# The first value of a reciprocal root moves from an integer trick on VectorE to logarithm and exponential on ScalarE, and a scaling changes its place in VectorE's order

## The chip, the cores and the metric

The kernel runs on one core of one Trainium2 chip. The metric is device time in microseconds of one execution; several executions are timed, and one more is recorded by the profiler.

## The reference, cut to what matters

The program has two attention layers and a feed-forward layer with low-rank adapters, all in float32. The change touches the second attention layer: 8 sequences of 128 tokens, 32 query heads that share 8 key/value heads of 128 numbers, and a paged cache of 512 earlier keys and values for each sequence. Queries and new keys are normalised by the root of their mean square before the rotation.

```python
def _rmsnorm(t, w):
    var = jnp.mean(t * t, axis=-1, keepdims=True)
    return t * jax.lax.rsqrt(var + EPS) * w
...
q = _rmsnorm(q, q_norm_w)
k = _rmsnorm(k, k_norm_w)
...
q = _rope(q, pos)
k = _rope(k, pos)
...
k_all = jnp.concatenate([kc, k], axis=1)
v_all = jnp.concatenate([vc, v], axis=1)
...
scores = jnp.einsum('bqhd,bkhd->bhqk', q, k_all) * SCALE
scores = jnp.where(valid[:, None, None, :], scores, -1e+30)
probs = jax.nn.softmax(scores, axis=-1)
o = jnp.einsum('bhqk,bkhd->bqhd', probs, v_all)
```

The weights `q_norm_w` and `k_norm_w` are folded into the tables of the rotation. For each group of heads there are five roots per token: one for each of four query heads and one for the new key.

## The kernel before, in words

The second layer is a loop over 64 groups (`GROUPS`); a group is one key/value head with its four query heads, for one sequence. Every engine runs its own program, whose order is written out by hand, and the engines wait for each other by semaphores (`wait_ge` on a count; `since` is the same wait, left out when the count is zero). An engine takes its instructions in order: one that waits holds all that stand behind it. Each float32 operand of a matrix product is split into a high part, written by ACT as a copy, and a low part, which DVE or POOL makes by subtraction; a product is then three matmuls (high by high, high by low, low by high).

In group i TensorE first makes the scores of its four heads (`scores2`, L1504 to L1506), with the last chunk of the previous group's product with V between the second and the third head. Then it projects the next group's query, key and value (`proj`, L1461 to L1463 and L1324 to L1326), transposes the first two of five chunks of the normalised rows P (`p2T`, L1516), multiplies the previous group's result by the output weight (`wo2`), transposes the next query (`q2T`, L1478), and goes on in turn with transposes and products with V (`pv`, L1529 to L1531). Between the third and the fourth product stands the transpose of the next group's new key (`new_kT`, L1486).

Around the change, for the next group i + 1:

- ACT squares the four queries and the new key and sums each (`squares`, L1156 and L1160), and copies V's high part (L1163). Then it copies the high parts of P's chunks (`pT2_high`, L1202) and of the transposed query (`q2T_high`, L1173).
- DVE multiplies the query by the rotation's tables (`rope_q`, L881 and L883), makes V's low part (L857), and then the first value of the root (`rstd_guess`, L863 to L871): mean square plus a small constant, the integer shift and the magic number, and the mean times -0.5. Then it multiplies the new key by its tables (`rope_k`, L889 and L890) and makes the low parts of P's chunks 0 and 1 (`pT2_low`, L928), Q's low part (`q2T_low`, L900), chunk 2, the scaling of the new key by its root (`scale_k`, L895), and chunks 3 and 4. The new key's low part (L904) and the sum over heads (`accumulate`, L942) follow.
- POOL adds the two halves of the rotation for the query (L640), does one Newton step of four small instructions (L616, L619, L622, L626), adds the halves for the new key (L645), does two more steps, and writes the roots of the four heads times the score scale (L635). Before this part it multiplies the rows of P by their inverse sums (`norm2`, L672) and splits the cached keys (L667); behind it stand a low part of a weight (`split_weight`, L610, in most groups), a gather of cached key pages, and V's low part (L661).

TensorE's `new_kT` waits for `scale_k`, its fourth product with V for the low part of chunk 3, the second head's scores for `accumulate` of the group before the last one and for all low parts of P, and the first head's second half for the new key's low part. For group 0 the same work stands at the end of the first layer's loop (`n == STEPS + 4` and `STEPS + 7`); behind it, in DVE's order, come the last residual of the first layer and its transposes, for which the second layer waits.

Of the kernel before, what the change touches and what calls it, by code (L numbers as in the profile page):

```python
# [9 lines left out]
I32 = mybir.dt.int32  # L10
ALU = mybir.AluOpType
# [3 lines left out]
P = 128  # L15
# [37 lines left out]
RSQRT_MAGIC = 0x5F3759DF  # L53

def build_program(nc, I, out):

    ctx = ExitStack()
    with ctx:
# [110 lines left out]
        nr_i = s2("nr_i", [P, R2 + 1], I32)  # L169
# [348 lines left out]
        def pool_program(e):  # L518
# [93 lines left out]
            def newton(i, steps):  # L612
                if 0 in steps:
                    e.wait_ge(ev("dv_guess"), 2 * (i + 1))
                for n in steps:
                    e.tensor_tensor(nr_t[:, :], rstd[:, :], rstd[:, :], ALU.mult).then_inc(ev("po_nr"), 1)  # L616
                    done["nr"] += 1
                    e.wait_ge(ev("po_nr"), done["nr"])
                    e.tensor_tensor(nr_t[:, :], nr_t[:, :], nr_x[:, :], ALU.mult).then_inc(ev("po_nr"), 1)  # L619
                    done["nr"] += 1  # L620
                    e.wait_ge(ev("po_nr"), done["nr"])
                    e.tensor_scalar(out=nr_t[:, :], in0=nr_t[:, :], scalar1=1.5, scalar2=None, op0=ALU.add)\  # L622
                        .then_inc(ev("po_nr"), 1)
                    done["nr"] += 1
                    e.wait_ge(ev("po_nr"), done["nr"])
                    step = e.tensor_tensor(rstd[:, :], nr_t[:, :], rstd[:, :], ALU.mult)  # L626
                    if n < 2:
                        step.then_inc(ev("po_nr"), 1)
                        done["nr"] += 1
                        e.wait_ge(ev("po_nr"), done["nr"])  # L630
                    else:
                        step.then_inc(ev("po_rstd"), 1)
                        e.wait_ge(ev("po_rstd"), 2 * i + 1)
                        since(e, "dv_s2", 4 * (i - 1))
                        e.tensor_scalar(out=q_nscale[i % 2][:, :], in0=rstd[:, 0:R2], scalar1=-SCALE2, scalar2=None,  # L635
                                        op0=ALU.mult).then_inc(ev("po_rstd"), 1)
# [51 lines left out]
            for n in range(TICKS):  # L688
# [19 lines left out]
                if n == STEPS + 4:  # L708
                    rope_q(0)
                    newton(0, (0,))  # L710
                    rope_k(0)
                    newton(0, (1, 2))
# [3 lines left out]
            for i in range(GROUPS):  # L716
                for h in range(R2):
                    norm2(i, h)
                if i + 1 < GROUPS:
                    cached_kT_low(i + 1)  # L720
                    rope_q(i + 1)
                    newton(i + 1, (0,))
                    rope_k(i + 1)
                    newton(i + 1, (1, 2))
# [15 lines left out]
        def vector_program(e):  # L740
# [119 lines left out]
            def rstd_guess(i):  # L860
                e.wait_ge(ev("ac_sq"), 5 * (i + 1))
                since(e, "po_rstd", 2 * i)
                e.tensor_scalar(out=nr_x[:, :], in0=ssq[:, :], scalar1=1.0 / HD2, scalar2=EPS,  # L863
                                op0=ALU.mult, op1=ALU.add).then_inc(ev("dv_nr_x"), 1)
                e.wait_ge(ev("dv_nr_x"), i + 1)
                link(e.tensor_scalar(out=nr_i[:, :], in0=nr_x[:, :].bitcast(I32), scalar1=1, scalar2=None,
                                     op0=ALU.logical_shift_right), "nr")
                since(e, "dv_k_scale", i)
                e.tensor_scalar(out=rstd[:, :].bitcast(I32), in0=nr_i[:, :], scalar1=-1.0,
                                scalar2=float(RSQRT_MAGIC), op0=ALU.mult, op1=ALU.add).then_inc(ev("dv_guess"), 1)  # L870
                e.tensor_scalar(out=nr_x[:, :], in0=nr_x[:, :], scalar1=-0.5, scalar2=None, op0=ALU.mult)\  # L871
                    .then_inc(ev("dv_guess"), 1)

# [18 lines left out]
            def scale_k(i):  # L892
                e.wait_ge(ev("po_rstd"), 2 * i + 1)
                e.wait_ge(ev("po_rope"), 2 * (i + 1))
                e.tensor_scalar(out=qk[:, R2, :, :], in0=qk[:, R2, :, :], scalar1=rstd[:, R2:R2 + 1], scalar2=None,  # L895
                                op0=ALU.mult).then_inc(ev("dv_k_scale"), 1)
# [86 lines left out]
            for n in range(TICKS):  # L983
# [24 lines left out]
                if n == STEPS + 4:  # L1008
                    rope_q(0)
                    new_v_low(0)  # L1010
                    rstd_guess(0)
                    rope_k(0)
# [6 lines left out]
            for i in range(GROUPS):  # L1019
# [13 lines left out]
                if nxt:  # L1033
                    rope_q(i + 1)
                    new_v_low(i + 1)
                    rstd_guess(i + 1)
# [9 lines left out]
                if nxt:  # L1046
                    q2T_low(i + 1)
                pT2_low(i, 2)
                if nxt:
                    scale_k(i + 1)  # L1050
# [15 lines left out]
        def scalar_program(e):  # L1066
# [80 lines left out]
            def sines():  # L1147
                e.wait_ge(ev("po_ang"), 1)
                e.activation(sin, ang, ACT.Sin).then_inc(ev("ac_sin"), 1)
                e.activation(cos, ang, ACT.Sin, scale=0.5).then_inc(ev("ac_sin"), 1)  # L1150

            def squares(i):
                since(e, "dv_nr_x", i)
# [9 lines left out]
                e.activation(VN_h[i % 2][:, :], b5[:, HD2:2 * HD2], ACT.Copy).then_inc(ev("ac_vn"), 1)  # L1163

# [79 lines left out]
            for n in range(TICKS):  # L1244
# [30 lines left out]
                if n == STEPS + 4:  # L1275
                    squares(0)
                if n == STEPS + 7:
# [6 lines left out]
            for i in range(GROUPS):  # L1284
# [10 lines left out]
                else:  # L1295
                    ffn_T_high(0)
                pT2_high(i, 0)
                pT2_high(i, 1)
# [466 lines left out]
```

## Time and profile before

| | |
|---|---|
| median of 3 runs | 1423.77 us (1423.73 to 1425.53) |
| profiled execution | 1422.82 us |
| its span, first to last instruction | 1420.9 us |
| mean granted TensorE clock | 0.978 |
| busy: TensorE, DVE, POOL, ACT | 93%, 69%, 71%, 62% |

The second layer's groups run from about 265 us to 1369 us of the span, at some 17.2 us each. In the rows, the first number is the start in us from the beginning of the span and the second the duration of one instruction, or of several merged ones; a bracket at the end of a row gives the idle time of the engine just before it and what ended it. Instructions that follow at once overlap a little, so their starts are closer together than their durations are long.

### The profile page before, as it was taken

How to read it: one execution, taken by the hardware profiler on the slowest of the kernel's cores; microseconds unless marked ns; L12 is line 12 of the kernel's file. 1: busy time of each engine (PE TensorE's matmuls, PEld its weight loads, DVE VectorE, ACT ScalarE, POOL GpSimd, SP SyncE). 2: the span in 40 equal slices, each digit the busy share in tenths (PEclk: the TensorE clock that was granted, in tenths of full speed). 3: DMA queues.
4: the chain of work that ended last, by engine and by line, in shares of the span. 5: the costliest groups of instructions: out<-in, count | busy, mean ns of one | idle time of the engine just before them, and what ended most of it. 6: DMA issues, size and time to landing. Idle time of an engine off the chain costs nothing.

```text
span 1420.9 us, 29450 instructions
## 1 busy us (share of the span) xinstructions
PE 1327.3 (93%) x7824; PEld 1133.5 (80%) x7824; DVE 981.1 (69%) x2655; ACT 877.6 (62%) x2581; POOL 1010.9 (71%) x1522
## 2 busy tenths in 40 slices
PE   4688987699999999999999999999999999999998
PEld 3566765588888888888888888888888888888876
DVE  5356673577777777777777777777777777777742
ACT  3468777466666666666666666666666666655531
POOL 1595414588788878887788788878877887778820
PEclk9898998899999999999999999999999999999999
DMA  6757764244224522442343234323442343232123
GB/s 217 192 147 201 199 152 115 51 127 127 75 61 127 135 62 81 131 105 62 90 128 99 60 92 127 99 67 92 134 102 61 100 137 80 61 70 62 37 40 104
DMA packets 244486, 149.54 MB, mean 105 GB/s; under 512 B 159963, under 2 KB 206427, under 8 KB 243299
## 3 DMA queue, kind: packets, MB, share of 16 engines
q1 hardware_dynamic: 239714, 130.90, 35.7%
q0 software_dynamic: 4608, 16.78, 3.6%
q8 instruction: 65, 1.06, 0.3%
q14 instruction: 99, 0.80, 0.2%
HBM read 118.22 MB, written 29.36 MB: 104 GB/s over the span
## 4 chain that ended last, share of the span: by engine, by line
PE 48%; DVE 18%; POOL 16%; issue 8%; ACT 7%; DMA 3%; SPq 1%; POOLq 0%; ACTq 0%; DVEq 0%
DVE stats L863 5%; PE pair L1504 5%; PE pair L1505 5%; PE pair L1506 5%; ACT sq_junk L1156 5%; PE bank L1463 4%; PE bank L1461 4%; PE bank L1462 4%; PE bank L1529 3%; POOL stats L622 3%; DVE qk L881 3%; POOL stats L619 3%; POOL stats L626 3%; DVE PT_l L928 3%; POOL stats L616 3%
## 5 line engine op out<-in xcount | busy, mean ns | idle before, releaser
L672 POOL TENSOR_TENSOR prob<-prob,stats 128x640 f32<-128x640 f32 x256 | 315.7, 1254 | 50.7 <-DVE stats L923 40.7
L914 DVE CUSTOM_DVE_ANT_0 prob<-pair,key_mask,stats 128x640 f32<-128x640 f32 x256 | 226.0, 884 | 65.3 <-PE pair L1506 65.3
L1195 ACT ACTIVATE prob<-prob,stats 128x640 f32<-128x640 f32 x256 | 213.0, 832 | 85.7 <-DVE stats L914 85.7
L1504 PE MATMUL pair<-KT_h,QT_h 128*128 128x320 f32 x512 | 159.2, 311 | 2.8 <-POOL KT_l L667 2.8
L1505 PE MATMUL pair<-KT_l,QT_h 128*128 128x320 f32 x512 | 159.4, 311 | 0.0
L1506 PE MATMUL pair<-KT_h,QT_l 128*128 128x320 f32 x512 | 159.2, 311 | 0.0
L1202 ACT ACTIVATE PT_h<-bank 128x512 fp32r<-128x512 f32 x214 | 125.3, 596 | 42.6 <-PE bank L1516 42.5
L928 DVE TENSOR_TENSOR PT_l<-bank,PT_h 128x512 fp32r<-128x512 f32 x214 | 142.3, 682 | 1.4 <-ACT PT_h L1202 1.4
L1529 PE MATMUL bank<-PT_h,V_h 128*128 128x512 f32 x256 | 123.6, 483 | 14.5 <-DVE PT_l L928 14.4
L881 DVE TENSOR_TENSOR qk<-bank,tabs 128x512 f32<-128x512 f32 x64 | 44.3, 692 | 125.6 <-ACT sq_junk L1156 125.6
L1516 PE MATMUL bank<-ident,prob 128*128 128x128 f32 x856 | 124.7, 272 | 0.0
L1173 ACT ACTIVATE QT_h<-pair 128x512 fp32r<-128x512 f32 x64 | 38.3, 598 | 130.4 <-PE pair L1478 130.4
L1516 PEld LDWEIGHTS bank<-ident,prob 128*128 128x128 f32 x856 | 101.9, 140 | 11.8
L1122 ACT ACTIVATE p<-p,nm 128x128 f32<-128x128 f32 x256 | 99.2, 393 | 18.6 <-DVE nm L820 18.4
L1324 PE MATMUL pair<-wog_h,OT_h 128*128 128x512 f32 x256 | 105.2, 411 | 1.8 <-DVE OT_l L933 1.8
L661 POOL TENSOR_TENSOR V_l<-kv,V_h 128x512 fp32r<-128x512 f32 x64 | 83.4, 1302 | 30.8 <-ACT V_h L1183 30.0
L1504 PEld LDWEIGHTS pair<-KT_h,QT_h 128*128 128x128 f32 x512 | 97.1, 190 | 8.8 <-issue 3.2
L1461 PE MATMUL bank<-wg_h,xT_h 128*128 128x512 f32 x256 | 101.7, 397 | 0.0
L1505 PEld LDWEIGHTS pair<-KT_l,QT_h 128*128 128x128 f32 x512 | 97.1, 190 | 5.7
L1531 PE MATMUL bank<-PT_h,V_l 128*128 128x512 f32 x256 | 101.4, 396 | 0.0
L1530 PE MATMUL bank<-PT_l,V_h 128*128 128x512 f32 x256 | 101.1, 395 | 0.0
L1462 PE MATMUL bank<-wg_l,xT_h 128*128 128x512 f32 x256 | 100.9, 394 | 0.0
(214 smaller groups left out, 3990.8 us busy)
## 6 DMA issues: line engine op xcount, KB each, us to landing
tabs<-tabs_dram SPq DMA_DIRECT2D x64, 256.0 KB, 4.5
kv<-rows_dram SPq DMA_DIRECT2D x64, 256.0 KB, 5.2
kv<-in_v_cache SPq DMA_DIRECT2D x1024, 16.0 KB
rows_dram<-rows_in SPq DMA_DIRECT2D x28, 512.0 KB, 3.3
wst<-in_w_qkv SPq DMA_DIRECT2D x32, 384.0 KB, 4.3
wost<-in_w_o SPq DMA_DIRECT2D x32, 256.0 KB, 3.2
lw_raw<-in_lora_w SPq DMA_DIRECT2D x7, 1024.0 KB, 7.4
qst<-qk_dram SPq DMA_DIRECT2D x48, 128.0 KB, 4.3
```

The lines of the kernel that those rows point to most:

```text
L672: e.tensor_tensor(prob[:, h, :], prob[:, h, :], inv2[:, h:h + 1].broadcast_to([P, KEYS]), ALU.mult)\
L914: e.tensor_tensor_reduce(out=prob[:, h, :].rearrange("p (a k) -> p a k", a=2), in0=pair[h % 2][:, :, 0:KEYS // 2], in1=key_mask[:, b, :].r ...
L928: e.tensor_tensor(PT_l[n % 3][:, :], (b6, b7, b2)[n % 3], f32(PT_h[n % 3][:, :]), ALU.subtract)\
L1195: e.activation(prob[:, h, :], prob[:, h, :], ACT.Exp, bias=nm2[:, h:h + 1], scale=-1.0, accum_out=sum2[:, h:h + 1]).then_inc(ev("ac_exp2"), 1)
L1202: e.activation(PT_h[n % 3][:, :], (b6, b7, b2)[n % 3], ACT.Copy).then_inc(ev("ac_pt"), 1)
L1461: e.matmul(b4, xT_h[:, c, cols], wg_h[w][:, c, 0:QC], start=(c == 0), stop=False)
L1462: e.matmul(b4, xT_h[:, c, cols], wg_l[w][:, c, 0:QC], start=False, stop=False)
L1504: e.matmul(o, QT_h[:, hc], KT_h[:, ks2], start=True, stop=False)
L1505: e.matmul(o, QT_h[:, hc], KT_l[:, ks2], start=False, stop=False)
L1506: last = e.matmul(o, QT_l[:, hc], KT_h[:, ks2], start=False, stop=True)
L1516: last = e.transpose(t[:, P * h:P * (h + 1)], prob[:, h, P * c:P * (c + 1)], ident[:, :])
L1529: e.matmul(b5, vh, PT_h[k][:, :], start=(c == 0), stop=False)
```

## The change

The guess moves to ACT: after the squares of the next group it takes the logarithm of the mean square plus the constant (the constant now comes from a column of `stats` that POOL fills once), and between the high parts of P's chunks 0 and 1 it writes `rstd` as the exponential of -0.5 times that. `rstd_guess` on DVE, the integer tile and the magic number go. POOL computes -0.5 times the mean square itself, and does one Newton step, behind the new key's addition. DVE's `scale_k` moves from behind chunk 2's low part to ahead of Q's low part, and becomes a `tensor_tensor` with the root broadcast over the 128 columns. ACT's program asks for the table set `natural_log_exp_and_others` after the sines of the first layer.

```diff
-        nr_i = s2("nr_i", [P, R2 + 1], I32)
+        ln_ms, eps = stats[:, 9, :], stats[:, 4, R2:R2 + 1]
...
-            def newton(i, steps):
-                if 0 in steps:
-                    e.wait_ge(ev("dv_guess"), 2 * (i + 1))
-                for n in steps:
...
+            def newton(i):
+                e.wait_ge(ev("ac_sq"), 5 * (i + 1))
+                e.tensor_scalar(out=nr_x[:, :], in0=ssq[:, :], scalar1=-0.5 / HD2, scalar2=-0.5 * EPS,
+                                op0=ALU.mult, op1=ALU.add).then_inc(ev("po_nr_x"), 1)
+                e.wait_ge(ev("ac_guess"), i + 1)
+                link(e.tensor_tensor(nr_t[:, :], rstd[:, :], rstd[:, :], ALU.mult), "nr")
+                e.wait_ge(ev("po_nr_x"), i + 1)
+                link(e.tensor_tensor(nr_t[:, :], nr_t[:, :], nr_x[:, :], ALU.mult), "nr")
+                link(e.tensor_scalar(out=nr_t[:, :], in0=nr_t[:, :], scalar1=1.5, scalar2=None, op0=ALU.add), "nr")
+                e.tensor_tensor(rstd[:, :], nr_t[:, :], rstd[:, :], ALU.mult).then_inc(ev("po_rstd"), 1)
...
                     rope_q(i + 1)
-                    newton(i + 1, (0,))
                     rope_k(i + 1)
-                    newton(i + 1, (1, 2))
+                    newton(i + 1)
...
-            def rstd_guess(i):
-                e.wait_ge(ev("ac_sq"), 5 * (i + 1))
...
             def scale_k(i):
                 e.wait_ge(ev("po_rstd"), 2 * i + 1)
                 e.wait_ge(ev("po_rope"), 2 * (i + 1))
-                e.tensor_scalar(out=qk[:, R2, :, :], in0=qk[:, R2, :, :], scalar1=rstd[:, R2:R2 + 1], scalar2=None,
-                                op0=ALU.mult).then_inc(ev("dv_k_scale"), 1)
+                k = qk[:, R2, :, :].rearrange("p a d -> p (a d)")
+                e.tensor_tensor(k, k, rstd[:, R2:R2 + 1].broadcast_to([P, HD2]), ALU.mult)\
+                    .then_inc(ev("dv_k_scale"), 1)
...
                 if nxt:
+                    scale_k(i + 1)
                     q2T_low(i + 1)
                 pT2_low(i, 2)
-                if nxt:
-                    scale_k(i + 1)
                 pT2_low(i, 3)
...
                 e.activation(cos, ang, ACT.Sin, scale=0.5).then_inc(ev("ac_sin"), 1)
+                e.preload_act_table_set("natural_log_exp_and_others")
...
+            def log_mean(i):
+                if i == 0:
+                    e.wait_ge(ev("po_eps"), 1)
+                e.wait_ge(ev("ac_sq"), 5 * (i + 1))
+                e.activation(ln_ms[:, :], ssq[:, :], ACT.Ln, bias=eps[:, :], scale=1.0 / HD2).then_inc(ev("ac_ln"), 1)
+
+            def rstd_guess(i):
+                e.wait_ge(ev("ac_ln"), i + 1)
+                since(e, "po_rstd", 2 * i)
+                since(e, "dv_k_scale", i)
+                e.activation(rstd[:, :], ln_ms[:, :], ACT.Exp, scale=-0.5).then_inc(ev("ac_guess"), 1)
...
+                if nxt:
+                    log_mean(i + 1)
                 pT2_high(i, 0)
+                if nxt:
+                    rstd_guess(i + 1)
                 pT2_high(i, 1)
```

## Rows read from the trace of the kernel before

**Rows 1.** The page: busy time by engine, and the chain that ended last by engine.
```profile
PE 1327.3 (93%) x7824; PEld 1133.5 (80%) x7824; DVE 981.1 (69%) x2655; ACT 877.6 (62%) x2581; POOL 1010.9 (71%) x1522
...
PE 48%; DVE 18%; POOL 16%; issue 8%; ACT 7%; DMA 3%; SPq 1%; POOLq 0%; ACTq 0%; DVEq 0%
```

**Rows 2.** Waits, 300 to 1380 us: who waited, total us, times, longest.
```profile
PEld bank L1529 <- DVE PT_l L928: 25.7, 64, 0.6
```

**Rows 3.** Timeline of TensorE, 702 to 722 us: start, duration, instruction, idle before.
```profile
706.39 0.60 PE L1516 MATMUL pair<-ident,prob 128*128 128x128 f32 x4
706.83 0.60 PE L1516 MATMUL bank<-ident,prob 128*128 128x128 f32 x4
...
712.48 0.40 PE L1531 MATMUL bank<-PT_h,V_l 128*128 128x512 f32 x1
...
713.07 0.48 PE L1529 MATMUL bank<-PT_h,V_h 128*128 128x512 f32 x1
713.38 0.39 PE L1530 MATMUL bank<-PT_l,V_h 128*128 128x512 f32 x1
713.62 0.40 PE L1531 MATMUL bank<-PT_h,V_l 128*128 128x512 f32 x1
713.86 0.30 PE L1486 MATMUL bank<-ident,qk 128*128 128x128 f32 x1
714.37 0.50 PE L1529 MATMUL bank<-PT_h,V_h 128*128 128x512 f32 x1 [0.21 <-DVE PT_l L928]
714.71 0.39 PE L1530 MATMUL bank<-PT_l,V_h 128*128 128x512 f32 x1
...
716.04 0.31 PE L1504 MATMUL pair<-KT_h,QT_h 128*128 128x320 f32 x1
```

**Rows 4.** Timeline of DVE, 702 to 722 us.
```profile
707.79 1.29 DVE L863 TENSOR_SCALAR stats<-stats 128x5 f32<-128x5 f32 x1
...
711.33 0.69 DVE L900 TENSOR_TENSOR QT_l<-pair,QT_h 128x512 fp32r<-128x512 f32 x1 [0.19 <-ACT QT_h L1173]
...
713.43 0.29 DVE L895 TENSOR_SCALAR qk<-qk,stats 128x128 f32<-128x128 f32 x1 [0.81 <-POOL stats L626]
713.63 0.68 DVE L928 TENSOR_TENSOR PT_l<-pair,PT_h 128x512 fp32r<-128x512 f32 x1
714.23 0.68 DVE L928 TENSOR_TENSOR PT_l<-bank,PT_h 128x512 fp32r<-128x512 f32 x1
...
715.03 0.68 DVE L942 TENSOR_TENSOR acc<-pair,acc 128x512 f32<-128x512 f32 x1
```

**Rows 5.** Timeline of POOL, 702 to 722 us.
```profile
701.13 5.05 POOL L672 TENSOR_TENSOR prob<-prob,stats 128x640 f32<-128x640 f32 x4 [0.68 <-DVE stats L923]
...
707.75 1.29 POOL L640 TENSOR_TENSOR qk<-qk,qk_sin 128x512 f32<-128x512 f32 x1 [0.33 <-DVE qk_sin L883]
...
710.78 0.46 POOL L645 TENSOR_TENSOR qk<-qk,qk_sin 128x128 f32<-128x128 f32 x1
711.20 0.19 POOL L616 TENSOR_TENSOR stats<-stats 128x5 f32<-128x5 f32 x1
...
713.48 0.32 POOL L635 TENSOR_SCALAR stats<-stats 128x4 f32<-128x4 f32 x1
```

**Rows 6.** Timeline of ACT, 702 to 722 us.
```profile
706.86 0.27 ACT L1163 ACTIVATE VN_h<-bank 128x128 fp32r<-128x128 f32 x1
...
710.70 0.60 ACT L1173 ACTIVATE QT_h<-pair 128x512 fp32r<-128x512 f32 x1 [1.85 <-PE pair L1478]
...
712.21 0.60 ACT L1202 ACTIVATE PT_h<-pair 128x512 fp32r<-128x512 f32 x1 [0.42 <-PE pair L1516]
713.35 0.60 ACT L1202 ACTIVATE PT_h<-bank 128x512 fp32r<-128x512 f32 x1 [0.54 <-PE bank L1516]
```

**Rows 7.** Groups of ACT before 260 us: count, busy us, mean ns, idle before.
```profile
L1122 ACT ACT_TABLE_LOAD x1 | 1.3, 1283 | 0.0
```

**Rows 8.** Timeline of DVE at the second layer's start, 248 to 268 us.
```profile
258.81 0.28 DVE L895 TENSOR_SCALAR qk<-qk,stats 128x128 f32<-128x128 f32 x1 [2.26 <-POOL stats L626]
```

More of the change, by code:

```diff
@@ L52 @@
 PI_SAFE = 3.1415925
-RSQRT_MAGIC = 0x5F3759DF
 def build_program(nc, I, out):
@@ L610, in split_weight @@
                 e.tensor_tensor(lo[:, c, :], raw[:, :], f32(hi[:, c, :]), ALU.subtract).then_inc(ev(f"po_wg{kind}"), 1)
-            def newton(i, steps):
-                if 0 in steps:
-                    e.wait_ge(ev("dv_guess"), 2 * (i + 1))
-                for n in steps:
[L616 to L636, printed above, removed]
@@ new lines, in newton @@
+            def newton(i):
[8 more added lines that the diff above has]
+                e.tensor_tensor(rstd[:, :], nr_t[:, :], rstd[:, :], ALU.mult).then_inc(ev("po_rstd"), 1)
+                e.wait_ge(ev("po_rstd"), 2 * i + 1)
+                since(e, "dv_s2", 4 * (i - 1))
+                e.tensor_scalar(out=q_nscale[i % 2][:, :], in0=rstd[:, 0:R2], scalar1=-SCALE2, scalar2=None,
+                                op0=ALU.mult).then_inc(ev("po_rstd"), 1)
@@ L708, in pool_program @@
                 if n == STEPS + 4:
+                    e.memset(eps[:, :], EPS).then_inc(ev("po_eps"), 1)
                     rope_q(0)
-                    newton(0, (0,))
                     rope_k(0)
-                    newton(0, (1, 2))
+                    newton(0)
             phase1_done(e)
@@ L858, in new_v_low @@
                     .then_inc(ev("dv_vn"), 1)
-            def rstd_guess(i):
-                e.wait_ge(ev("ac_sq"), 5 * (i + 1))
[L862 to L872, printed above, removed]
             def rope_q(i):
@@ L1010, in vector_program @@
                     new_v_low(0)
-                    rstd_guess(0)
                     rope_k(0)
@@ L1035, in vector_program @@
                     new_v_low(i + 1)
-                    rstd_guess(i + 1)
                     rope_k(i + 1)
@@ L1150, in sines @@
                 e.activation(cos, ang, ACT.Sin, scale=0.5).then_inc(ev("ac_sin"), 1)
+                e.preload_act_table_set("natural_log_exp_and_others")
             def squares(i):
-                since(e, "dv_nr_x", i)
+                since(e, "po_nr_x", i)
                 e.wait_ge(ev("pe_q"), i + 1)
@@ L1276, in scalar_program @@
                     squares(0)
+                    log_mean(0)
+                    rstd_guess(0)
                 if n == STEPS + 7:
```

## The prediction

> **What bounds the kernel now.** I read the page's busy shares and chain first, then the waits of the second layer, then one group engine by engine. TensorE is busy for 93% of the span, yet the chain that ended last is only 48% TensorE: DVE holds 18% of it and POOL 16% [rows 1]. So a latency chain through the small engines meets TensorE at one place in each group and holds it there. The waits name the place: the weight load of L1529, 64 times and 25.7 us, always for DVE's PT_l at L928 [rows 2].
>
> In the group around 714 us TensorE goes from the start of L1531 (713.62) through the new key's transpose at L1486 (713.86) and L1529 (714.37) to the start of L1530 (714.71): 1.09 us [rows 3]. One chunk earlier the same stretch, with four transposes instead of one, takes 712.48 to 713.38, 0.90 us. Four transposes cost 706.83 - 706.39 = 0.44 us, 0.11 each, so without a stall the later stretch should take 0.90 - 3 x 0.11 = 0.57 us. The stall is 1.09 - 0.57 = 0.52 us, more than the 0.21 us shown as idle, because the matmul after a late weight load is slow too.
>
> Why it is late: DVE sat 0.81 us in front of the key's scaling (L895, 713.43), waiting for POOL's third Newton step, and chunk 3's low part (L928, 713.63) stands behind it in DVE's order [rows 4]. ACT had chunk 3's high part ready at 712.21 + 0.60 = 712.81 [rows 6]; DVE could have begun then.
>
> **The change part by part.**
>
> *Guess off DVE.* The first instruction of the old guess (L863) lasts 1.29 us for five columns, from 707.79, and beside it POOL's addition for Q (L640) runs from 707.75 for 1.29 us [rows 4, 5]. It goes, with three small ones behind it. rope_k on DVE (two 128x128 operations, at most 0.29 each, the size of L895) can then begin at 707.79 and end by 708.4. This removes no TensorE time by itself; it frees POOL's rope_k from waiting.
>
> *POOL.* rope_q still ends at 707.75 + 1.29 = 709.04. Then come rope_k (0.46, the row at 710.78), the new scaling of the mean (a small TENSOR_SCALAR, nothing to 0.32; I take 0.32, the row of L635) and one step. The last two steps of before run from 711.20 to 713.4, so one is 1.1 us. With some 0.08 for hand-overs: 709.04 + 0.46 + 0.32 + 1.1 + 0.08 = 711.0 us against 713.4 before [rows 4, 5]. POOL is left 2.4 us free, ahead of the weight's and V's low parts.
>
> *ACT.* One logarithm and one exponential on 128x5. No such row exists; the nearest is 128x128 at 0.27 (L1163), so each costs between nothing and 0.27 us; I take 0.2 each, nearer the upper row since the fixed part must be most of it. They delay the first two high parts of P by up to 0.54 us. ACT is idle 1.85 us before QT_h (L1173, 710.70), so nothing behind that moves [rows 6]. If that cover were gone, QT_h would be late by the same 0.4.
>
> *scale_k ahead of Q's low part.* QT_l starts at 711.33 because ACT's QT_h ends at 711.30 [rows 4, 6]. scale_k, from 711.0 for 0.29, ends before that: it costs nothing, and QT_l and chunk 2 stay where they are. The cover is thin: whatever scale_k loses beyond 0.04 us is passed to QT_l, chunk 2's low part (0.6 us of pace each) and then to the third PV product.
>
> *What becomes late next.* Chunk 3's low part runs at about 712.85 to 713.55, and L1529 would be reached at 713.97, so that stall goes whole. Chunk 4's high part ends on ACT at 713.35 + 0.60 = 713.95 [rows 6], unchanged, so chunk 4's low part moves only from 714.23 to 713.98, 0.25 us, and the new key's low part and the accumulation (L942, 715.03, 0.68) move with it: the accumulation ends at 715.71 - 0.25 = 715.46 [rows 4]. The second head's scores wait for it; they start at 716.04 now and would start at 716.04 - 0.52 = 715.52 [rows 3]. What a release costs is seen before: the low part that ended at 713.63 + 0.68 = 714.31 let L1529 begin at 714.37, and the next matmul came 0.34 us later where the usual pace is 713.62 - 713.38 = 0.24, so about 0.06 + 0.10. Then the second head really runs at 715.46 + 0.16 = 715.62, 0.10 to 0.11 us late. I keep 0.52 - 0.11 = 0.41 us of each group. Bounds: 0.52 if that wait falls just in time, 0.36 if it is half as bad again.
>
> The normalised rows are the other near thing: POOL's four end at 701.13 + 5.05 = 706.18, the first transposes that need them begin at 706.39 [rows 3, 5]. Both hang on the same scores, so this 0.2 us of slack is not used up by a stall that ends before them.
>
> *Start of the second layer.* With nothing left to do, DVE waits there 2.26 us, until 258.81, for the first reciprocal root [rows 8]; the last residual of layer 1 stands behind it, and the first scores behind that. Two steps (2.2 us) and the end of the guess go from the chain ahead of it, more than the wait, so I take all 2.26 us.
>
> **Sum.** 63 groups have a next key: 63 x 0.41 = 25.8 us; with 2.3 at the start 28.1. The profiled execution took 1422.82 us (span 1420.9 and 1.9 around it): 1394.7. The median of the runs is 0.95 above that execution, so the forecast is 1395.7 us.
>
> **The rivals.**
>
> *A, another wait takes the place.* If the accumulation, the new key's low part or the normalised rows come 0.2 us later than reckoned, half of the stall returns: 0.2 us a group, 63 x 0.2 + 2.3 = 15 us, about 1409 us. For it: 0.25 us of movement on DVE against 0.52 on TensorE. Against: DVE is rid of over 1.3 us and POOL of 2.2 - 0.3 = 1.9 us of work in each group, and only the second head is met.
>
> *B, slower: the key's scaling comes late and now holds Q's low part.* Place: DVE between chunk 1 and QT_l. In the old order a late scale_k hurt chunk 3; in the new one it hurts chunk 2, whose product starts earlier. Chunk 2's low part ends at 711.33 + 0.6 + 0.68 = 712.61 and its product starts at 713.07, so it has 0.45 us to spare [rows 3, 4]; scale_k, 0.29 long and at 711.04 still harmless, may start up to 711.5; from 712.0 on (0.45 + the 0.52 regained) the kernel is slower than before. It would come if DVE isn't waiting when the root arrives and POOL has gone on to its long subtraction: scale_k then stands until about 713.2, QT_l and chunk 2 end 1.9 us late, net +1.4 a group where the weight piece is the long one and about +0.8 where it is short; 28 groups of each are 62 us, with the start's 2.3 off about 1483 us. The rows show that such blocking exists: L863's 1.29 us beside L640 [rows 4, 5], and L635's 0.32 us beside L895. Against: DVE should be done with chunk 1 by 709.6 and so stand waiting, as it did at 713.43 when it went first and POOL followed at 713.48.
> The Trainium skill (SBUF — State Buffer, Who interferes with whom) says that a DVE operation with two SBUF inputs contends with a GpSimd operation that reads SBUF, and that whichever starts first blocks the other; the new scale_k, a tensor_tensor of two SBUF operands, is of that kind, so the new form is no escape. By it the sum is unchanged if DVE goes first, and rival B's if POOL does.
>
> *C, slower: ACT reloads its function tables in each group.* The trace has table loads of 1283 ns [rows 7]. Two a group and the two new activations are at most 3.1 us against 1.85 idle: QT_h 1.25 late, less the 0.45 to spare is 0.8 of stall, less 0.41 regained is 0.4 a group: 63 x 0.4 - 2 = +23, about 1446 us. Against: before, the second layer runs squares, copies and exponentials without a load of its own (the last one stands in layer 1) [rows 7], and the change asks for one set by name ahead of it.
> The Trainium skill (ScalarE: Activation LUTs, Table sets: the hidden batching unit) states that this set holds both exp and ln, which would take this rival away; the trace of before has no logarithm to show it.
>
> *D, no change.* The chain's end isn't the root but ACT or POOL elsewhere: within 0.2% of 1424. Against it stands the 0.81 us wait at L895 in the row itself.
>
> **How the numbers follow.** Forecast 0.74, A 0.14, B 0.05, C 0.03, D 0.04. Forecast and A are faster by more than 0.2% (2.8 us, about what a measurement of this kernel can tell from no change): 0.88; D is the same, 0.04; B and C slower, 0.08. The forecast's own range goes from 0.52 x 63 + 2.3 = 35 us (1388.7) to 0.36 x 63 + 2.3 = 25 us (1398.8); with the start unsure by some 2 us and A included it is 1387 to 1411. Left out are B, C, D and the rare case past A.
>
> **What would show it.** Right: the wait of L1529 for L928 in the waits is gone or under 5 us; L895's successor waits for POOL before 711 in the group's own time and QT_l stays bound by ACT; L1531 to L1530 across the new key's transpose takes about 0.57 us; no table load after the start of the second layer; a new short wait of the second head's scores for the accumulation. Wrong: QT_l released by scale_k, chunk 2's product (L1529) waiting for DVE, a scale_k of more than 1 us, or the first transposes of P waiting for POOL's normalised rows.

## The result, and the profile after

| | before | after |
|---|---|---|
| median | 1423.75 us (1423.32 to 1425.53) | 1398.65 us (1396.59 to 1399.72) |
| profiled execution | 1422.82 us | 1399.05 us |
| its span | 1420.9 us | 1397.3 us |
| mean granted TensorE clock | 0.978 | 0.979 |

The ratio is 0.982, with a 95% interval of 0.9803 to 0.9837: 25.1 us less, where 28.1 were forecast (1395.7 us).

The page of the kernel after, busy time by engine and the chain that ended last, answers to [rows 1]. PE is TensorE and PEld its weight loads, DVE is VectorE, ACT is ScalarE, POOL is GpSimd; a small q marks an engine's sequencer.

```profile
PE 1314.3 (94%) x7824; PEld 1132.4 (81%) x7824; DVE 896.1 (64%) x2399; ACT 897.4 (64%) x2709; POOL 922.4 (66%) x1075
...
PE 88%; DMA 3%; POOL 2%; ACT 2%; issue 1%; DVE 1%; SPq 1%; ACTq 0%; DVEq 0%; POOLq 0%
```

TensorE's busy share went from 93% to 94% only; its share of the chain went from 48% to 88%. The chain says what limits the kernel, the busy share doesn't. The same is seen in the middle of layer 2. These are the views of busy time by stretch, first of the kernel before and then of the kernel after, from the second group's new key to the last one's: the stretch's length, busy time (and instructions) of TensorE, weight loads, DVE, ACT and POOL, granted clock, DMA share and GB/s.

```profile
282.70:1353.00 1070.30, 1057.07 (x6201) 919.50 (x6201) 801.45 (x1931) 685.16 (x1854) 868.67 (x1394) 1.00 0.36 93
```

```profile
282.50:1328.10 1045.60, 1045.60 (x6201) 919.97 (x6200) 719.23 (x1682) 704.22 (x1978) 781.77 (x959) 1.00 0.36 95
```

TensorE was idle for 13 of 1070 us, and the view shows no idle time now. Its busy time fell as well, by 11.5 us for the same 6201 matmuls. With the starts of all matmuls set side by side, as means over the 62 groups, nearly all of the gain lies in one step: from the new key's transpose to the product behind it TensorE took 0.50 us before and takes 0.03 now. Of these 0.47 us only 0.21 stood as idle time before; in the rest TensorE counts as busy with the transpose, which lasts 0.29 us and now runs beside the product. The matmul behind the late weight load was hardly slower: its successor came after 0.337 us before and comes after 0.316 now.

The waits of the kernel after, 290 to 1360 us (who waited, total us, times, longest), answer to [rows 2]: 25.7 us in 64 times became

```profile
PEld bank L1519 <- DVE PT_l L902: 0.5, 1, 0.5
```

TensorE's timeline after (start, duration, instruction) shows the place of [rows 3], the new key's transpose (now L1476) and the product behind it, and then the second head's scores.

```profile
686.94 0.40 PE L1521 MATMUL bank<-PT_h,V_l 128*128 128x512 f32 x1
687.18 0.27 PE L1476 MATMUL bank<-ident,qk 128*128 128x128 f32 x1
687.21 0.48 PE L1519 MATMUL bank<-PT_h,V_h 128*128 128x512 f32 x1
687.52 0.39 PE L1520 MATMUL bank<-PT_l,V_h 128*128 128x512 f32 x1
...
688.72 0.31 PE L1496 MATMUL pair<-KT_h,QT_l 128*128 128x320 f32 x1
688.86 0.40 PE L1494 MATMUL pair<-KT_h,QT_h 128*128 128x320 f32 x1
689.10 0.31 PE L1495 MATMUL pair<-KT_l,QT_h 128*128 128x320 f32 x1
```

From L1521 to L1520 it is 687.52 - 686.94 = 0.58 us (1.09 before). The second head's scores show no idle time in brackets, but their pace does: 689.10 - 688.86 = 0.24 us where the others take 0.145, so 0.095 us of waiting is drawn into the matmul.

POOL's timeline after, for [rows 5], and DVE's, for [rows 4]:

```profile
697.90 1.30 POOL L628 TENSOR_TENSOR qk<-qk,qk_sin 128x512 f32<-128x512 f32 x1 [0.34 <-DVE qk_sin L856]
699.17 0.46 POOL L633 TENSOR_TENSOR qk<-qk,qk_sin 128x128 f32<-128x128 f32 x1
699.71 0.20 POOL L613 TENSOR_SCALAR stats<-stats 128x5 f32<-128x5 f32 x1
699.99 0.20 POOL L616 TENSOR_TENSOR stats<-stats 128x5 f32<-128x5 f32 x1
...
700.88 0.20 POOL L620 TENSOR_TENSOR stats<-stats 128x5 f32<-128x5 f32 x1
701.16 0.32 POOL L623 TENSOR_SCALAR stats<-stats 128x4 f32<-128x4 f32 x1
701.57 1.85 POOL L609 TENSOR_TENSOR wg_l<-wst,wg_h 128x768 fp32r<-128x768 f32 x1
```

```profile
699.06 0.68 DVE L902 TENSOR_TENSOR PT_l<-bank,PT_h 128x512 fp32r<-128x512 f32 x1
701.11 0.29 DVE L869 TENSOR_TENSOR qk<-qk,stats 128x128 f32<-128x128 f32 x1 [1.37 <-POOL stats L620]
701.53 0.69 DVE L874 TENSOR_TENSOR QT_l<-pair,QT_h 128x512 fp32r<-128x512 f32 x1
...
704.17 0.69 DVE L902 TENSOR_TENSOR PT_l<-bank,PT_h 128x512 fp32r<-128x512 f32 x1 [0.44 <-ACT PT_h L1186]
...
704.98 0.68 DVE L916 TENSOR_TENSOR acc<-pair,acc 128x512 f32<-128x512 f32 x1
```

DVE is through with chunk 1 at 699.74, waits 1.37 us for the root, does `scale_k` (L869) in 0.29 us and then Q's low part. Low parts of later chunks wait for ACT, not for the root.

ACT's timeline after, for [rows 6], and its groups of table loads over the whole span (count | busy us, mean ns | idle before), for [rows 7]:

```profile
697.16 0.30 ACT L1141 ACTIVATE stats<-stats 128x5 f32<-128x5 f32 x1
...
697.83 0.21 ACT L1147 ACTIVATE stats<-stats 128x5 f32<-128x5 f32 x1
...
700.90 0.60 ACT L1157 ACTIVATE QT_h<-pair 128x512 fp32r<-128x512 f32 x1 [1.64 <-PE pair L1468]
```

```profile
L1041 ACT ACT_TABLE_LOAD x1 | 1.3, 1283 | 0.7 <-PEq L1748 0.7
L1120 ACT ACT_TABLE_LOAD x1 | 1.3, 1283 | 0.0
L1122 ACT ACT_TABLE_LOAD x1 | 1.3, 1283 | 0.0
```

The logarithm and the exponential take 0.30 and 0.21 us with 1.64 us of idle time behind them, and no table is loaded in layer 2.

Where the 23.6 us between the two spans lie, by the starts of the same matmuls in both:

| stretch | before | after | difference, us |
|---|---|---|---|
| start to layer 1's last product with V (L1420, L1410) | 247.72 | 251.06 | +3.34 |
| from there to the first scores of layer 2 | 17.08 | 14.41 | -2.67 |
| first scores to the second group's new key | 17.89 | 17.00 | -0.89 |
| 62 groups, new key to new key | 1070.32 (17.263 each) | 1045.64 (16.865 each) | -24.68 |
| last new key to the end | 67.89 | 69.14 | +1.25 |

### The profile page after: what moved, and what is told of

It is laid out like the page before. It is cut to its first block, busy times and chain, and to the rows that moved or that the text cites. A ratio compares the mean times of both kernels' runs of the same rounds, so it can differ in the third digit from the quotient of the medians.

```text
span 1397.3 us, 28813 instructions
## 1 busy us (share of the span) xinstructions
PE 1314.3 (94%) x7824; PEld 1132.4 (81%) x7824; DVE 896.1 (64%) x2399; ACT 897.4 (64%) x2709; POOL 922.4 (66%) x1075
## 4 chain that ended last, share of the span: by engine, by line
PE 88%; DMA 3%; POOL 2%; ACT 2%; issue 1%; DVE 1%; SPq 1%; ACTq 0%; DVEq 0%; POOLq 0%
PE bank L1506 7%; PE pair L1494 6%; PE pair L1496 5%; PE pair L1495 5%; PE bank L1519 5%; PE bank L1521 5%; PE bank L1520 5%; PE pair L1314 5%; PE pair L1315 5%; PE pair L1316 5%; PE bank L1451 4%; PE bank L1453 4%; PE bank L1452 4%; PE pair L1506 3%; PE bank L1315 2%; PE bank L1316 2%
## 5 line engine op out<-in xcount | busy, mean ns | idle before, releaser
L1494 PE MATMUL pair<-KT_h,QT_h 128*128 128x320 f32 x512 | 164.8, 322 | 3.0 <-POOL KT_l L655 3.0
L1496 PE MATMUL pair<-KT_h,QT_l 128*128 128x320 f32 x512 | 159.3, 311 | 0.0
L1494 PEld LDWEIGHTS pair<-KT_h,QT_h 128*128 128x128 f32 x512 | 97.1, 190 | 14.3 <-issue 3.2
L1315 PE MATMUL pair<-wog_l,OT_h 128*128 128x512 f32 x256 | 101.6, 397 | 0.0
L1316 PE MATMUL pair<-wog_h,OT_l 128*128 128x512 f32 x256 | 101.4, 396 | 0.0
L1453 PE MATMUL bank<-wg_h,xT_l 128*128 128x512 f32 x256 | 101.3, 396 | 0.0
```

The source lines that it names most:

```text
L1315: e.matmul(o, ah, bl, start=False, stop=False)
L1316: last = e.matmul(o, al, bh, start=False, stop=(n == len(pairs) - 1))
L1494: e.matmul(o, QT_h[:, hc], KT_h[:, ks2], start=True, stop=False)
L1496: last = e.matmul(o, QT_l[:, hc], KT_h[:, ks2], start=False, stop=True)
```

## The experiments

The time of a whole run varies here by some 4 us either way, and in the traces most of that lies in layer 1. Each ratio below is to the kernel before on the same chip. Each trace also gives its period: the time from the second group's new key to the last one's, over 62. Between traces of kernels that should agree in layer 2 it differs by under 0.01 us (0.6 us over all groups). The theory is the prediction's: a root that comes late stands in DVE's order ahead of chunk 3's low part. Its rivals: the move alone does it; less work on DVE does it; the place of the scaling doesn't matter.

### The changed kernel again

> The changed kernel as it is, to have its time on the same chip as the three beside it. All theories: 1398.7 us, 1396 to 1400, since its four runs so far lie there.

Measured: 1396.56 us (1392.84 to 1399.71) against 1425.74, ratio 0.9803 (0.9785 to 0.982); period 16.865. It is the yardstick of the next three, which ran on the same chip.

### The table load later

```diff
                 e.activation(cos, ang, ACT.Sin, scale=0.5).then_inc(ev("ac_sin"), 1)
-                e.preload_act_table_set("natural_log_exp_and_others")
...
+                if n == 19:
+                    e.preload_act_table_set("natural_log_exp_and_others")
                 if n < STEPS:
                     exp1(n)
```

> Only the place of ACT's table load differs: behind the copies of layer 1's output and hidden state at step 19 and right ahead of the exponentials, where the kernel before had its load by itself. Theory: the load right behind the sines holds those two copies by 1.3 us (its row starts at 114.79, the copies come at 116.08 and 116.62, where before they came at 114.15 and 114.67 ahead of the load at 115.26), TensorE idles 2.48 us at 118.04 and runs slower after it, and the batch ends 28.67 us after the one before it instead of 25.78. So 2.9 us come back: about 1395.8, 1394 to 1398. Rival: the 2.9 us are chance of this execution's clock: 1398.7 as the changed kernel.

The +3.34 us of layer 1 begin here. ACT's timeline of the kernel before and then of the kernel after, behind the sines:

```profile
114.15 0.61 ACT L1139 ACTIVATE oT_h<-on 128x512 fp32r<-128x512 f32 x1
114.67 0.57 ACT L1085 ACTIVATE hT_h<-pair 128x512 fp32r<-128x512 f32 x1
115.26 1.28 ACT L1122 ACT_TABLE_LOAD   x1
```

```profile
114.79 1.28 ACT L1122 ACT_TABLE_LOAD   x1
116.08 0.63 ACT L1110 ACTIVATE oT_h<-on 128x512 fp32r<-128x512 f32 x1
116.62 0.58 ACT L1056 ACTIVATE hT_h<-pair 128x512 fp32r<-128x512 f32 x1
```

Before, the load came of itself at the first exponential, behind two copies that TensorE needs; the explicit request puts it ahead of them. TensorE's timeline after then has

```profile
118.04 0.58 PE L1314 MATMUL pair<-wa_h,hT_h 128*128 128x256 f32 x1 [2.48 <-DVE hT_l L787]
```

Measured: 1397.3 us (1393.05 to 1401.66), ratio 0.9816 (0.9797 to 0.9834): no difference from the changed kernel (1396.56) that this resolves. The expected size missed. The two batches of layer 1 around the load, from the first product with V of the second batch to that of the fourth, take 49.82 to 49.95 us in the seven traces of this document with the late load (before, this one and five below) and 50.17 to 52.76 in the seven with the early one, 51.3 on average. The granted clock doesn't explain this: over these batches it was 0.90 in the trace before and 0.90 in the one after, and the late ones keep their time at anything from 0.90 to 0.97. So the early load costs some 1.4 us on average, not 2.9, and what else layer 1 differed by in the first pair of traces is the spread of the runs. In whole runs these 1.4 us are not shown.

### The sum over heads earlier

```diff
                 if nxt:
+                    if prev:
+                        accumulate(i - 1)
                     scale_k(i + 1)
                     q2T_low(i + 1)
...
-                if prev:
+                elif prev:
                     accumulate(i - 1)
```

> The changed kernel with the sum over heads of the previous group moved in DVE's order from the group's end to ahead of the key's scaling, into the 1.37 us that DVE idles there. Theory: what is left of the old stall is the second head's scores waiting for that sum (0.24 instead of 0.145 us from 688.72 to 688.86 and 689.10), 0.095 us a group, 63 groups, 6 us: about 1392.7, 1391 to 1395. Rival 1: that short wait is for chunk 4's low part, not for the sum: 1398.7. Rival 2: the sum waits for TensorE's output product there (its last matmul starts at 699.97) and pushes the key's scaling and Q's low part: slower than 1399.

Measured: 1390.82 us (1388.87 to 1391.37), ratio 0.9755 (0.9739 to 0.977); period 16.771, which is 0.094 less than 16.865. TensorE's timeline of this kernel at the second head's scores (its L1496 is the line that was L1494):

```profile
685.71 0.31 PE L1498 MATMUL pair<-KT_h,QT_l 128*128 128x320 f32 x1
685.86 0.31 PE L1496 MATMUL pair<-KT_h,QT_h 128*128 128x320 f32 x1
686.00 0.31 PE L1497 MATMUL pair<-KT_l,QT_h 128*128 128x320 f32 x1
```

The step from L1496 to L1497 is 0.14 us where it was 0.24. The short wait that the prediction held back from each group was real and was DVE's accumulation.

### Both edits

> The two edits of the kernels beside it together. Theory: independent of each other, 6.0 + 2.9 us: about 1389.8, 1388 to 1393. Rivals: as for the two alone, the sum of what those show.

Measured: 1388.47 us (1386.73 to 1391.81), ratio 0.9743 (0.9725 to 0.9762); period 16.771. This beats both kernels: 37.3 us under the kernel before and 8.1 under the changed one on the same chip. What the late load adds to the early sum (2.35 us by the medians) is within the two intervals.

### One step instead of three, nothing else

The kernel before with the second and third Newton steps left out; the one that stays stands ahead of the key's rotation on POOL, where the first stood, with the integer trick on DVE as its first value.

```diff
-                    newton(i + 1, (0,))
+                    newton(i + 1, (2,))
                     rope_k(i + 1)
-                    newton(i + 1, (1, 2))
```

> The kernel before with one Newton step in place of three and nothing else (two steps are left out): guess on DVE, old order, old form. The root is then there at about 710.8 instead of 713.4 in the time of the group around 714. Theory A, the late root alone made the stall and nothing takes its place: 25 us in the groups and 2 at the start, about 1397. Theory B, the same, but the key's scaling, which now comes to its old place behind chunk 2 without waiting, at about 712.6, meets POOL in its subtraction of a weight (from 711.6, 1.84 or 1.28 us long) and is held until that ends: chunk 3 is late as before in the 28 groups of the long one, partly in the others: 1405 to 1412. Rival, that the guess had to leave DVE for the gain: above 1418.

Measured: 1406.73 us (1404.21 to 1406.98), ratio 0.9864 (0.9841 to 0.9887); period 16.984, waits of the fourth product for DVE 12.6 us in 36 times. Removing two steps alone brings some 70% of the gain by the period (0.279 of 0.398). The rest is lost because `scale_k` in its old place runs beside POOL's subtractions: 276 to 1362 ns, median 698. In the 28 groups with the long piece it takes 880 to 928 ns and ends 0.08 us behind the piece.

### The scaling in its old place

```diff
                 if nxt:
-                    scale_k(i + 1)
                     q2T_low(i + 1)
                 pT2_low(i, 2)
+                if nxt:
+                    scale_k(i + 1)
```

> The changed kernel with the key's scaling back in its old place behind chunk 2's low part. Theory A: the root has long been there, the scaling needs 0.2 us, chunk 3 is in time: 1398.7, within 2 us of the changed kernel. Theory B, POOL's subtraction holds it: in the 28 groups of the long one it runs until 703.42 in the time of the group around 700, where the scaling would start at 702.75; chunk 3 is then some 0.3 us late for its product, 28 x 0.3 = 8 us: about 1407; nothing in the other groups. Rival, that the move itself brought the gain: above 1418.

Measured: 1398.47 us (1397.58 to 1399.93), ratio 0.9803 (0.978 to 0.9827); period 16.871. `scale_k` took 281 to 828 ns, median 360, so it does meet POOL there, but TensorE waits for the low part only 2.1 us in 10 times. I expected 1407; with the root this early the move is worth nothing that can be measured.

### The scaling one place later, behind Q's low part

```diff
-                    scale_k(i + 1)
                     q2T_low(i + 1)
+                    scale_k(i + 1)
```

> The changed kernel with the key's scaling one place later, behind Q's low part. DVE then comes to it at about 702.1 and not waiting, while POOL is in its subtraction (701.57 to 703.42 long, to 702.87 short). Theory A, no blocking: chunk 2 is 0.2 us later and still in time: 1398.7. Theory B, whichever starts first holds the other: scaling held until 703.42 and 702.87, chunk 2 done some 1.2 and 0.6 us too late for its product: 28 x 1.2 + 28 x 0.6 = 50 us, about 1445, and rows of the scaling of up to 1.5 us instead of 0.29. The Trainium skill (SBUF - State Buffer, Who interferes with whom) states B for an operation with two SBUF inputs.

Measured: 1427.81 us (1426.1 to 1430.38), ratio 1.0012 (1.0 to 1.0024); period 17.352. One place costs the whole gain. The timelines of this kernel, DVE, then POOL, then TensorE:

```profile
711.80 0.69 DVE L874 TENSOR_TENSOR QT_l<-pair,QT_h 128x512 fp32r<-128x512 f32 x1 [1.79 <-ACT QT_h L1157]
712.41 1.32 DVE L869 TENSOR_TENSOR qk<-qk,stats 128x128 f32<-128x128 f32 x1
```

```profile
711.74 1.84 POOL L609 TENSOR_TENSOR wg_l<-wst,wg_h 128x768 fp32r<-128x768 f32 x1
```

```profile
714.38 0.50 PE L1519 MATMUL bank<-PT_h,V_h 128*128 128x512 f32 x1 [0.60 <-DVE PT_l L902]
```

DVE waits here for Q, POOL goes on to its subtraction, and `scale_k` then needs 1.32 us instead of 0.29, ending when POOL's subtraction does (712.41 + 1.32 = 713.73; 711.74 + 1.84 = 713.58). This is rival B's mechanism. Its price is 0.49 us a group against the changed kernel, less than I then expected (1445 us). Here Q's low part goes first and chunk 2 is what is held: the row of TensorE shows its product waiting 0.60 us. The price follows POOL's piece: in the 28 groups with the long one `scale_k` takes 1300 to 1430 ns and it is 17.65 us from one new key to the next, in the 28 with the short one 741 to 886 ns and 17.08 us; the changed kernel has 16.86 and 16.87 us there.
The Trainium skill (SBUF — State Buffer, Who interferes with whom) says that the order of issue decides which of DVE and GpSimd is blocked, not the shape of the operation. The trace agrees: the same 128x128 operation takes 0.29 us when it is first and 1.32 when it is second.

### The scaling's form

```diff
-                k = qk[:, R2, :, :].rearrange("p a d -> p (a d)")
-                e.tensor_tensor(k, k, rstd[:, R2:R2 + 1].broadcast_to([P, HD2]), ALU.mult)\
-                    .then_inc(ev("dv_k_scale"), 1)
+                e.tensor_scalar(out=qk[:, R2, :, :], in0=qk[:, R2, :, :], scalar1=rstd[:, R2:R2 + 1], scalar2=None,
+                                op0=ALU.mult).then_inc(ev("dv_k_scale"), 1)
```

> The changed kernel with the key's scaling as the tensor_scalar that it was before, in its new place. Theory: DVE stands waiting for the root and goes first, as it did before at 713.43, so the form is worth nothing there: 1398.7, within 2 us, and the row stays at 0.29 us. Rival: the form counts, the scalar form collides with POOL's next instruction: a row of more than 0.4 us and above 1405.

Measured: 1397.36 us (1395.88 to 1398.92), ratio 0.9797 (0.9772 to 0.9822); period 16.865, `scale_k` 277 to 289 ns. The form is worth nothing in this place.

### Three steps in the new order, and the move alone

The changed kernel with the step done three times:

```diff
-                link(e.tensor_tensor(nr_t[:, :], rstd[:, :], rstd[:, :], ALU.mult), "nr")
                 e.wait_ge(ev("po_nr_x"), i + 1)
+                for n in range(3):
+                    link(e.tensor_tensor(nr_t[:, :], rstd[:, :], rstd[:, :], ALU.mult), "nr")
...
```

> The changed kernel with three Newton steps in place of one; the guess stays on ACT and the key's scaling ahead of Q's low part. The root is then 2.2 us later, at about 713.2 in the time of the group around 714. Theory: the scaling now holds Q's low part and chunk 2, whose product is reached at 713.07; chunk 2 is done at about 714.7, 1.7 us too late, and the old 0.5 us at chunk 3 is not added: 1.7 x 63 + 2 = 109 us above the changed kernel, about 1506, 1490 to 1520. Rival 1, the gain came from the guess leaving DVE: below 1410. Rival 2, a late root costs the same wherever it is waited for: about 1424.

The kernel before with `scale_k` ahead of Q's low part:

```diff
                 if nxt:
+                    scale_k(i + 1)
                     q2T_low(i + 1)
                 pT2_low(i, 2)
-                if nxt:
-                    scale_k(i + 1)
```

> The kernel before with the move alone: the key's scaling ahead of Q's low part, guess on DVE, three steps. Theory: the root comes at 713.4 as before, Q's low part and chunk 2 stand behind it, chunk 2's product is 1.9 us late in place of 0.5 at chunk 3: about 1.4 us a group, 63 groups, 90 us: 1515, 1495 to 1530. Rival, the order as such is worth something: 1424 or less.

Measured: 1507.36 us, ratio 1.0559 (1.0529 to 1.0588), and 1522.24 us, ratio 1.0663 (1.0638 to 1.0687). DVE's timeline of the one and of the other:

```profile
710.06 0.29 DVE L874 TENSOR_TENSOR qk<-qk,stats 128x128 f32<-128x128 f32 x1 [3.69 <-POOL stats L621]
```

```profile
713.64 0.28 DVE L895 TENSOR_SCALAR qk<-qk,stats 128x128 f32<-128x128 f32 x1 [2.32 <-POOL stats L626]
```

Expected were about 1506 and 1515 us, and no rival's time came out. Both hold Q's low part and the chunks behind it for a late root; TensorE waits 97.5 us in 57 times in the one and 108.5 in 57 in the other. So the move is only to be had with an earlier root: by itself it costs 6.6%.

### One step on POOL ahead of the key's rotation, with the scaling moved

The one-step kernel from above (two steps left out) with `scale_k` ahead of Q's low part, by the same edit as in the last diff.

> The kernel before with one Newton step in place of three (two are left out) and the key's scaling moved, guess still on DVE: the change without ACT. It tells what the guess on ACT brings beside two steps less. Theory: POOL comes to the new key's addition only after the step and the roots' scaling, at about 711.1 instead of 709.2, so the scaling starts at about 711.6 instead of 711.0; chunk 2 is done at 713.1, just too late for its product at 713.07: 0.1 to 0.2 us a group, and the scaling meets no subtraction because DVE stands waiting: 1402 to 1411. Rival, that this is all the gain and ACT's part is worth nothing in time: 1397.

Measured: 1475.39 us (1473.5 to 1475.65), ratio 1.0335 (1.0317 to 1.0353). This missed by 65 us. DVE's timeline and then POOL's:

```profile
712.05 1.22 DVE L893 TENSOR_SCALAR qk<-qk,stats 128x128 f32<-128x128 f32 x1 [0.55 <-POOL qk L645]
```

```profile
711.16 0.23 POOL L635 TENSOR_SCALAR stats<-stats 128x4 f32<-128x4 f32 x1
711.48 0.47 POOL L645 TENSOR_TENSOR qk<-qk,qk_sin 128x128 f32<-128x128 f32 x1
711.90 1.29 POOL L610 TENSOR_TENSOR wog_l<-wost,wog_h 128x512 fp32r<-128x512 f32 x1
```

DVE did stand waiting, as the prediction demanded, and was blocked all the same. What let it go was the end of the key's rotation (L645), and POOL went from that straight into its subtraction at 711.90, 0.15 us before DVE began. Over the 64 groups `scale_k` took 286 to 1775 ns, median 1260: 1755 to 1775 in the 28 with the long piece and 1206 to 1226 in the 28 with the short one, with POOL 0.14 to 0.15 us ahead in all 56, and TensorE waited 78.5 us in 58 times. That gave a new theory: waiting isn't enough; the instruction that releases DVE must be one behind which POOL itself waits.

### The same with the step last

```diff
-                    newton(i + 1, (2,))
                     rope_k(i + 1)
+                    newton(i + 1, (2,))
```

> As the kernel with one step and the scaling moved (guess on DVE, two steps left out), but on POOL the new key's addition now stands ahead of the step, as in the changed kernel. There the scaling was let go by the addition, and POOL, which had nothing to wait for, was in its weight subtraction 0.15 us before DVE began: rows of 1.45 us. Now the scaling is let go by the step, and POOL's next instruction, the roots' scaling, waits for the same step. Theory, who has no wait of its own goes first: the row falls to 0.29 us, DVE ends chunk 2 about 0.1 to 0.2 us too late only: 1403 to 1411. Rival, the scalar form or the late start collides whatever lets it go: rows above 1 us and above 1450.

Measured: 1396.22 us (1394.46 to 1397.22) against 1422.93, ratio 0.9811 (0.9791 to 0.983); period 16.860. DVE's timeline and then POOL's:

```profile
695.51 1.29 DVE L861 TENSOR_SCALAR stats<-stats 128x5 f32<-128x5 f32 x1
...
699.27 0.29 DVE L893 TENSOR_SCALAR qk<-qk,stats 128x128 f32<-128x128 f32 x1 [0.42 <-POOL stats L626]
```

```profile
699.04 0.20 POOL L626 TENSOR_TENSOR stats<-stats 128x5 f32<-128x5 f32 x1
699.33 0.32 POOL L635 TENSOR_SCALAR stats<-stats 128x4 f32<-128x4 f32 x1
699.73 1.85 POOL L610 TENSOR_TENSOR wg_l<-wst,wg_h 128x768 fp32r<-128x768 f32 x1
```

Now the releaser is the step's last instruction (L626), and POOL's next one (L635) waits for that result as well. DVE starts 0.06 us ahead of it, and it is L635 that is stretched, 0.32 us against 0.23 in the kernel with the step first. The swap of two POOL steps is worth 5.2% (ratios 1.0335 and 0.9811), some 75 us, and DVE goes first by 0.05 us in 63 of the 64 groups, as the theory has it. One thing this swap doesn't separate: L635 waits for the same step, but it is also short: by its rows here, 0.23 to 0.32 us, it could hold DVE for no longer than that even if it went first. A long instruction of POOL that waits for the same result was not tried.

This kernel keeps the integer trick on DVE with its 1.29 us (L861) and is as fast as the changed one. So in time the logarithm and the exponential bring nothing by themselves. The reason to have them would be that one step behind them is as exact as three behind the trick; no run here measured how exact the root is, so this is argued and not shown.

## Why the prediction was right

- **The stall.** It goes whole, as reckoned: 0.58 us for the stretch against 0.57 predicted, and the wait of the fourth product is gone. Its size was right because it was taken from starts. The reason given for its being more than the idle 0.21 us was wrong: not a slow matmul (0.02 us), but the transpose, under which half of the wait was hidden. Removing two steps alone gives 0.279 us a group, 17 us; the rest of the 0.398 hangs on `scale_k` not being held beside POOL.
- **What is late next.** The accumulation was named, with 0.10 to 0.11 us; it is 0.095 by the pace of the scores and 0.094 by the kernel that takes it away. A group gives 0.398 us where 0.41 was kept: 0.7 us over all. That this came so close is in part luck. The prediction took 0.10 us of the release's price from 714.37 to 714.71 against a usual 0.24, but the same step without a stall is 713.38 - 713.07 = 0.31 us [rows 3], which leaves 0.03. Read so, the sum would have kept about 0.49 us a group and come out some 5 us lower, at about 1391. The scores, another kind of matmul, then did show a price of 0.095 us.
- **The root's time.** POOL's addition for Q puts the two groups side by side (707.75 before, 697.90 after, 9.85 apart): `scale_k` starts at 701.11 + 9.85 = 710.96, predicted 711.0. Two small errors cancel in it: POOL's scaling of the mean takes 0.20 us, not 0.32, and the hand-overs, for which 0.08 us was allowed in all, take 0.08 us twice on POOL and 0.03 to DVE.
- **ACT.** 0.30 and 0.21 us against 0.2 each, the logarithm above the 0.27 us given as the upper bound, under idle time that shrank from 1.85 to 1.64. Rival C falls: three table loads in the whole span, none in layer 2.
  The Trainium skill (ScalarE: Activation LUTs, Table sets: the hidden batching unit) says that one set holds exp and ln; the trace agrees, 64 of each in layer 2 with no load between them.
- **The thin cover of `scale_k`.** It ends at 701.40 and Q's high part at 701.50, 0.10 us of cover against 0.04 predicted. That it is cover and not room is shown by the four kernels in which a late or blocked scaling gave 1428 to 1522 us.
- **Rival B's condition** was too weak. "DVE should stand waiting" was argued from one row; the kernel with the step first shows DVE waiting and blocked. In the changed kernel POOL's next instruction (L623, 0.32 us) waits for the same root, and is short. The kernel with the step first meets the block in the rival's own place, at 1475.39 us where the rival said 1483. Two errors stand behind this nearness. The 1.4 and 0.8 us a group were called net, but 1.9 late less 0.45 to spare is 1.45: the 0.41 regained was not taken off as it was in rival C, and with it the sum comes to about 1461. And the block costs more than that sum gave it: against the kernel with the step last, 1.57 us a group with the long piece and 1.00 with the short one.
- **The start of layer 2** was sized at 2.26 us and gave 2.67, and the first group, left out of the sum but for its stall, 0.89 instead of 0.41.
- **Layer 1 was priced at nothing, and that is the term that was off.** The prediction asked whether a table would be loaded again, not where the request puts the load. It is some 1.4 us of the 3.34; the rest is not told apart from the runs' own spread, in which the first scores begin anywhere from 261.1 to 266.2 us. The 1.25 us at the end are treated below. With -24.68 - 0.89 - 2.67 = -28.24 the steps that were reckoned gave what was reckoned (28.1); 3.34 + 1.25 = 4.59 went elsewhere. So the median of 1398.65 us stands 2.95 us above the forecast, at the slow edge of its own range (1398.8).

- **Rivals A and D.** A fell: no other wait took the stall's place beyond the 0.10 us that the sum held back. D fell with the result.

Open: what makes layer 1 differ by some 5 us from trace to trace was not looked into.

## What to carry to other kernels

A small late result costs by where it stands in an in-order queue: find what is queued behind the instruction that waits for it, and move that instruction forward only together with its input, since the move alone can cost more than the stall. When two engines can block each other, read which instruction lets the waiting one go and what the other engine does next: in the fast orders here it was a short instruction that waits for the same result, in the slow one a long one that waits for nothing, and there the waiting engine lost. An explicit request for a function table was loaded where it was written, so look at what stands behind it; here it held two copies that TensorE needed, for some 1.4 us.

## What the runs showed that I had not expected

- The order of two steps on POOL changed the time by 5.2% (1475.39 and 1396.22 us) without changing the work, because it decided who started first: `scale_k` median 1260 ns in the one and 286 in the other.
- A DVE operation of five columns that takes 1.29 us beside POOL (L863 before, L861 above) looked like the part worth removing; it costs nothing where DVE has time.
- The end of the program was 1.25 us longer in the profiled execution after. In the view by stretches TensorE's granted clock was 0.88 at 1334 to 1336 us, 0.50 (the 1.2 GHz level) at 1336 to 1338 and 0.77 at 1338 to 1340, with TensorE busy 1.38 us in the 2 us before 1334 and 0.78 us in the next 2. Before, in the same places with 1.68 and 0.47 us, it stayed 1.00, and so it did in the second trace of the changed kernel. In the fourteen traces of this document the end takes 67.43 to 67.89 us in seven, where the clock stays at 1.00, and 68.99 to 69.18 us in seven, where it falls to 0.50; both sorts occur with the guess on DVE and with it on ACT, so this belongs to the execution and not to the change.
